# Self-attention value products in two lots of 256 queries, and a last half filled with small pieces of the cross-attention's work

### Which function is being tuned?

```python
x = x + proj(mha(ada_ln_q(x), ada_ln_kv(ctx)))     # first cross-attention, 64 keys
xn = ada_ln(x, t_emb, ln1)
x = x + mha(xn, xn, xn, sa)                        # self-attention, 1024 keys
x = x + mha(x, u, u, ca)                           # second cross-attention, 64 keys
xn = ada_ln(x, t_emb, ln2)
x = x + (gelu(xn @ ffn_w1 + ffn_b1) @ ffn_w2 + ffn_b2)
```

### Which lines change?

The value products of a step (12 of 16 in a half, `whole` tells the others) are made in two lots of 256 queries, one behind each of the step's two pairs of scores. The first pair of scores of step 0 that a half used to begin with is issued before the last value products of the half before (`begin_half`). In the last half the first unit's work is cut into pieces of a few matmuls, one after each pair of scores (`start_last`), and VectorE, not ScalarE and GpSimd, takes its transposes and queries. The second unit's output projection, transposes, queries and scores move from the MLP of the first unit to its cross-attention. The normalised self-attention of a unit with `c == 0` goes to `xT` and not to `outT` or `selfT`.

```diff
--- before.py
+++ after.py
@@ -218,7 +218,11 @@
 
         def self_out(c, b):
 
-            return outT[b] if (c, b) == UNITS[0] else selfT
+            return xT[:, :, b] if c == 0 else selfT
+
+        def high_rows(n, b):
+
+            return n * 2 * DB - (DB if n > NC else 0)
 
         def token_rows(c, b, first=0, n=QB):
...
 
@@ -603,14 +608,12 @@
                 for c in range(NC):
                     store_sums(NG - 1, b, c)
                     invert_sums(c, b)
-                    if (c, b) == (1, 0):
-                        low_cross(0, 0)
-                    elif (c, b) == (0, 1):
+                    if (c, b) == (0, 1):
                         bias_cross(0, 0)
             for i, (c, b) in enumerate(UNITS):
                 after = UNITS[i + 1] if i + 1 < len(UNITS) else None
                 root(px, c, b)
-                if after:
+                if i > 0 and after:
                     low_cross(*after)
                 low_rows(p4, "hT_high", "hT_low", c, b)
...
+            def product(out, left, right, n, m):
+
+                k, d = m // n, m % n
+                l, r = PRODUCTS[k]
+                return nc.tensor.matmul(out, left(l, d), right(r, d), start=(m == 0), stop=(m == len(PRODUCTS) * n - 1))
+
+            def project_part(w, b, k0, done, low, first, last):
+
+                for m in range(first, last):
+                    o, j = m // (len(PRODUCTS) * DB), m % (len(PRODUCTS) * DB)
+                    if o == 0 and j == 2 * DB:
+                        pe.wait_ge(*low)
+                    mm = product(bank(b, k0 + o), lambda l, d: w[:, l, d, o * P:(o + 1) * P],
+                                 lambda r, d: xT[:, r, b, d, :], DB, j)
+                    if j == len(PRODUCTS) * DB - 1:
+                        mm.then_inc(done[b], 1)
+
+            def project_rows_part(src, w, b, k0, done, i, first, last):
+
+                for m in range(first, last):
+                    mm = product(bank(b, k0 + i // 2)[:, (i % 2) * D:(i % 2 + 1) * D],
+                                 lambda l, d: src[:, l, d, i * P:(i + 1) * P], lambda r, d: w[:, r, d, :], DB, m)
+                if i % 2 and last == len(PRODUCTS) * DB:
+                    mm.then_inc(done[b], 1)
+
             def project(w, b, k0, done, low):
 
...
                             for h in range(2):
@@ -897,6 +925,22 @@
                                  qs[b][rows, j // 2, ch * CH:(ch + 1) * CH],
                                  start=True, stop=True).then_inc(sa_st_full, 1)
 
+            def whole(s):
+
+                return s % TB in (0, TB - 1)
+
+            def weigh_part(half, b, s, part):
+
+                ch, kb = s // TB, s % TB
+                if part == 0:
+                    pe.wait_ge(sa_exp_done, half * STEPS * HG + (s + 1) * HG)
+                cols = slice(part * CH // 2, (part + 1) * CH // 2)
+                for j in range(HG):
+                    last = nc.tensor.matmul(ps[32 * j:32 * j + 32, 3, cols], v_grp[:, b, kb, j, :],
+                                            probs[:, (s % 2) * HG + j, cols], start=False, stop=False)
+                if part == 1:
+                    last.then_inc(sa_pv_done, 1)
+
             def weigh(half, b, s):
 
                 ch, kb = s // TB, s % TB
@@ -923,14 +967,23 @@
                     return (half + 1, n) if ahead >= 1 else None
                 return (half + 2, n - QT) if ahead >= 2 else None
 
+            def begin_half(half, b, ahead):
+
+                for i in range(2):
+                    score(half, b, 0, 2 + i)
+                    if ahead >= 2:
+                        if i == 0:
+                            begin_tile(half + 1, LEAD)
+                        tile_chunk(LEAD, i)
+
             def attend_group(g, b, ahead, following, beside=None):
 
 
                 half = g * NB + b
                 for s in range(STEPS):
                     for k in range(2):
-                        if k == 1 and s > 0:
-                            weigh(half, b, s - 1)
+                        if (s, k) == (0, 0):
+                            continue
                         at = tile_of(half, s, k, ahead)
                         if k == 1 and s == STEPS - 1 and following is not None:
                             await_stack(*following)
@@ -945,11 +998,20 @@
                                 if i == 0:
                                     begin_tile(*at)
                                 tile_chunk(at[1], i)
+                        if beside is not None:
+                            beside(2 * s + k - 1)
+                        if s > 0 and whole(s - 1):
+                            if k == 0:
+                                weigh(half, b, s - 1)
+                        elif s > 0 and (k == 0 or s != TURN_STEP):
+                            weigh_part(half, b, s - 1, k)
                     if s == TURN_STEP and ahead >= 1:
                         pe.wait_ge(sa_exp_done, half * STEPS * HG + TURN_SLOT - 2)
                         turn_maxima(half + 1)
-                    if beside is not None:
-                        beside(s)
+                    if s == TURN_STEP:
+                        weigh_part(half, b, s - 1, 1)
+                if following is not None:
+                    begin_half(half + 1, following[1], ahead)
                 weigh(half, b, STEPS - 1)
 
             def turn_maxima(a):
@@ -981,6 +1043,7 @@
                 rows = stack_rows(HEADS[i] % 2, 0, ROWS_M)
                 nc.tensor.matmul(ps[:, score_bank(i), :], ks[0][rows, HEADS[i] // 2, 0:P],
                                  qs[0][rows, HEADS[i] // 2, 0:CH], start=True, stop=True).then_inc(sa_st_full, 1)
+            begin_half(0, 0, 2)
             with pe.Fori(0, NG - 1) as g:
                 attend_group(g, 0, 2, (g, 1))
...
@@ -1029,51 +1092,71 @@
                     elif f < HF and i == QB - 1:
                         last.then_inc(p4["hid_used"], 1)
 
-            def start_last(s):
-
-                if s == 3:
+            def start_last(n):
+
+                if n == 0:
                     pe.wait_ge(sa_max_done, HALVES * QT)
                     pe.wait_ge(sa_maxT_ready, HALVES)
                     pe.wait_ge(w_split, 2 * 8)
-                    out_self(0, 0)
-                elif s == 5:
-                    turn_cross(0, 0)
-                elif s == 8:
-                    query_cross(0, 0)
-                elif s >= STEPS - QB:
-                    pe.wait_ge(kbd_ready, 3)
-                    scores(px, NC, 0, (s - (STEPS - QB),))
+                    pe.wait_ge(p4["outT_ready"][0], DB)
+                if n < 2 * QB:
+                    at = n % 2 * len(PRODUCTS)
+                    project_rows_part(self_out(0, 0), w_out[:, 0], 0, 0, p4["so_full"], n // 2, at, at + len(PRODUCTS))
+                elif n in (2 * QB + 1, 2 * QB + 2):
+                    d = n - 2 * QB - 1
+                    pe.wait_ge(p4["x2_ready"][0], 2)
+                    for i in range(QB):
+                        last = nc.tensor.transpose(bank(0, d)[:, i * P:(i + 1) * P],
+                                                   token_rows(0, 0)[:, i, d * P:(d + 1) * P], ident[:])
+                    last.then_inc(px["xT_full"][0], 1)
+                elif QUERY_AT <= n < QUERY_AT + 8:
+                    at = n - QUERY_AT
+                    if at == 0:
+                        pe.wait_ge(px["xT_high"][0], high_rows(NC, 0) + DB)
+                    project_part(w_out[:, 1], 0, 2, px["q_full"], (px["xT_low"][0], (NC + 1) * DB),
+                                 (at * 3 + 1) // 2, (at * 3 + 4) // 2)
+                elif SCORES_AT <= n < SCORES_AT + 2 * QB:
+                    at = n - SCORES_AT
+                    if at == 0:
+                        pe.wait_ge(kbd_ready, 3)
+                    scores(px, NC, 0, (at // 2,), (at % 2,))
 
             attend_group(NG - 1, 0, 1, (NG - 1, 1))
             attend_group(NG - 1, 1, 0, None, start_last)
             pe.wait_ge(vbd_ready, 2)
             shift(px, NC, 0)
-            for d in range(DB):
-                weights(px, NC, 0, d * PB, (d + 1) * PB)
-                attend(px, 1, NC, 0, d)
+            weights(px, NC, 0, 0, PB)
             pe.wait_ge(sa_exp_done, HALVES * STEPS * HG)
+            out_self(0, 1)
+            attend(px, 1, NC, 0, 0)
+            weights(px, NC, 0, PB, PB + 2)
+            turn_cross(0, 1)
+            weights(px, NC, 0, PB + 2, NP)
+            attend(px, 1, NC, 0, 1)
             for ch in range(NC):
                 pe.wait_ge(sums_taken[ch], HALVES)
+            query_cross(0, 1)
             out_cross(0, 0)
+            scores(px, NC, 1, range(2))
             for i, (c, b) in enumerate(UNITS):
                 former = UNITS[i - 1] if i > 0 else None
                 after = UNITS[i + 1] if i + 1 < len(UNITS) else None
                 n, e = (after[0] + NC, after[1]) if after else (None, None)
                 if former:
                     mlp_out(*former, 6)
```

(100 more changed lines are left out.)

### What does the profiler show before the change?

One profiled execution on the slowest core, in us unless ns is written; L12 is line 12 of the kernel. 1 busy time (PEld: TensorE's weight loads), 2 busy tenths in 40 slices (PEclk: granted clock), 3 DMA queues, 4 the chain that ended last, 5 costly groups with the idle time before them and its releaser, 6 DMA issues.

```text
span 826.2 us, 12637 instructions
## 1 busy us (share of the span) xinstructions
PE 741.9 (90%) x4382; PEld 425.3 (51%) x4382; DVE 608.4 (74%) x847; ACT 421.8 (51%) x753; POOL 149.2 (18%) x144
## 2 busy tenths in 40 slices
PE   4889999888999999999999999988886999998987
PEld 4866656773343333333333333323445777686667
DVE  7849897758988989898898868823237767697653
ACT  1234334330047878777777867775641543514521
POOL 6433210224430000000000005001101405004020
PEclk9879999995569999999999979997897999999989
DMA  8400002258551332415150505010211000000000
GB/s 262 147 1 1 2 1 85 77 190 229 111 129 52 96 86 77 104 57 118 36 135 28 136 29 129 15 68 2 74 60 53 1 1 27 1 2 26 2 25 27
DMA packets 25439, 55.73 MB, mean 67 GB/s; under 512 B 4114, under 2 KB 11460, under 8 KB 23860
## 3 DMA queue, kind: packets, MB, share of 16 engines
q1 hardware_dynamic: 22788, 47.62, 21.2%
q0 software_dynamic: 2608, 7.54, 2.9%
HBM read 27.42 MB, written 14.81 MB: 51 GB/s over the span
## 4 chain that ended last, share of the span: by engine, by line
PE 64%; DVE 15%; ACT 11%; issue 3%; DMA 3%; POOL 2%; SPq 1%; POOLq 0%; ACTq 0%; DVEq 0%
PE ps L896 16%; PE ps L910 16%; PE ps L641 11%; ACT probs L1704 8%; PE ps L695 6%; PE ps L876 4%; PE ps L1023 3%; DVE negmax_g L1474 3%; DVE negmax L1184 3%; PE ps L697 2%; DMA x_tok<-in_x_dram 2%; PE ps L672 2%; POOL xT L501 2%; DVE tmp L1212 2%; PE ps L706 2%
## 5 line engine op out<-in xcount | busy, mean ns | idle before, releaser
L1474 DVE TENSOR_REDUCE negmax_g<-ps 128x1 f32<-128x1024 f32 x256 | 302.2, 1219 | 47.3 <-PE ps L876 45.5
L1704 ACT ACTIVATE probs<-ps 128x512 f32<-128x512 f32 x512 | 265.6, 606 | 133.0 <-PE ps L896 79.7
L896 PE MATMUL ps<-qs,ks 50*128 50x512 f32 x510 | 195.4, 469 | 23.4 <-ACT probs L1704 18.1
L876 PE MATMUL ps<-ka,qa 48*128 48x512 f32 x448 | 184.8, 486 | 0.8 <-DVE negmax_g L1474 0.8
L896 PEld LDWEIGHTS ps<-qs,ks 50*128 50x128 f32 x510 | 85.6, 191 | 186.1 <-ACT probs L1704 152.8
L910 PE MATMUL ps<-probs,v_grp 128*32 128x512 f32 x1024 | 141.8, 627 | 0.0
L876 PEld LDWEIGHTS ps<-ka,qa 48*128 48x128 f32 x448 | 78.0, 194 | 12.4 <-DVE negmax_g L1474 5.8
L1212 DVE RECIPROCAL tmp<-ps 128x512 f32<-128x512 f32 x16 | 53.7, 3355 | 41.1 <-PE ps L709 41.1
L695 PE MATMUL ps<-qT,kbd 128*128 128x512 f32 x192 | 61.4, 446 | 1.5 <-ACT maxT L1611 1.4
L551 POOL DMA_DIRECT2D att_sums<-sums x16 | 8.8, 551 | 293.6 <-ACT sums L1711 293.6
L501 POOL TENSOR_TENSOR xT<-xh,xT 128x512 fp32r<-128x512 f32 x32 | 40.3, 1281 | 101.5 <-ACT xh L1589 93.0
(11 more groups left out here) (177 smaller groups left out, 830.7 us busy)
## 6 DMA issues: line engine op xcount, KB each, us to landing
qs<-qa SPq DMA_DIRECT2D x14, 384.0 KB, 6.4
ks<-ka SPq DMA_DIRECT2D x14, 384.0 KB, 7.3
q_parts<-parts SPq DMA_DIRECT2D x8, 512.0 KB, 3.7
k_parts<-parts SPq DMA_DIRECT2D x8, 512.0 KB, 4.9
att_sums<-sums POOLq DMA_DIRECT2D x16, 256.0 KB, 2.7
qa<-q_parts SPq DMA_DIRECT2D x28, 128.0 KB, 3.0
ka<-k_parts SPq DMA_DIRECT2D x28, 128.0 KB, 2.7
x_tok<-in_x_dram SPq DMA_DIRECT2D x4, 512.0 KB, 10.8
```

Of the source, the lines that this page charges most:

```text
L876: mm = nc.tensor.matmul(ps[:, 4 + 2 * h + k, :], q_at[rows, slot, q * P:(q + 1) * P], k_at[rows, slot, k * CH:(k + 1) * CH], start=True, s ...
L896: nc.tensor.matmul(ps[:, score_bank(u), :], ks[b][rows, j // 2, kb * P:(kb + 1) * P], qs[b][rows, j // 2, ch * CH:(ch + 1) * CH], start=Tr ...
L1474: nc.vector.tensor_reduce(negmax_g[:, h * QT // 2 + at:h * QT // 2 + at + 1], ps[:, 4 + 2 * h:6 + 2 * h, :].rearrange("p a n -> p (a n)"), ...
L1704: nc.scalar.activation(probs[:, (s % 2) * HG + heads_of(half)[i], :], ps[:, score_bank(u), :], ACT.Exp, scale=SCALE).then_inc(sa_exp_done, 1)
```

### How fast was the old version?

| what | value |
|---|---|
| time, median of 3 (lowest to highest) | 830.23 us (827.48 to 833.33) |
| profiled execution: its own time, its span | 827.82 us, 826.2 us |
| busy: PE, DVE, ACT, POOL | 741.9, 608.4, 421.8, 149.2 us |
| value products (L910): one of 128x512 | 617 ns median, 1024 records |
| exponentials of the self-attention (L1704) | 606 ns mean, 512 |
| maxima of the self-attention (L1474) | 1219 ns mean, 256, two in a step |
| stretch 400 to 440 us: PE, DVE, ACT busy | 37.85, 34.89, 31.43 us |
| stretch 620 to 640 us: PE, DVE, ACT busy | 12.61, 15.59, 2.80 us |
| stretch 660 to 700 us: PE, DVE, ACT busy | 38.16, 27.03, 17.96 us |

### What did the forecast say?

The prediction took the self-attention loop to be bound by a chain of waits of 2.61 us a step, not by ScalarE or VectorE. Its sum was 830 + 21 - 3 - 8 = 840 us, range 811 to 858 us.

### Did it help?

Change in run time: +8.0%.

| | before | after |
|---|---|---|
| time, median of 4 (lowest to highest) | 831.78 us (827.48 to 836.8) | 903.74 us (891.62 to 909.84) |
| profiled execution: its own time, its span | 827.82 us, 826.2 us | 891.62 us, 890.0 us |
| busy in the span: PE, DVE, ACT | 741.9, 608.4, 421.8 us | 781.5, 620.9, 417.2 us |

The change made the kernel slower by 8%: the ratio is 1.0801, with a 95% interval of 1.0741 to 1.0861. Two of the four executions after (907.47 and 909.84 us), in which TensorE was granted the low clock for longer, are left out of this ratio, which so stands for some 67 us and not for the 72 us between the medians.

A forecast was written before the change was run, and what follows sets the result against it.

The forecast's parts named there:

- That a step would be slower, and by which wait: Self-attention loop: ScalarE may begin the next step only when the second lot is done; chance 0.45 for slower by over 1%.
- The size of the round: Self-attention loop, 12 steps of seven halves: a round of 2.86 us, 0.25 us more, +21 us in all.
- The borders of the halves: Next half's second pair of scores ahead of last value products: about 0.44 us at each of seven borders, -3 us.
- The end: Behind the last half: second unit's output and query projections leave the chain, with vector and scalar work between, perhaps -8 us.
- The last half: Last half of the self-attention: its filler is the same work in smaller pieces, on the same round, 0 us.
- The other side: Self-attention loop: both lots hide behind exponentials, a step about 2.5 us, time 810 us; chance 0.33 for faster by over 1%.

### Why the direction was right and the size wrong

**The main cause.** The change costs 8.0% because its second lot of value products is on ScalarE's way. ScalarE overwrites, in the next step, the set of probabilities that this lot reads, and the lot now stands behind two more scores in TensorE's queue. A step of the self-attention grew from 2.61 to 3.10 us; in the profiled executions 84 such steps make 41 of the 63.8 us by which the span grew. Given a third set of probabilities, with the lots left where they are, a step took 2.46 us and the kernel 837.55 us, 1.2% above the kernel before. With the value products in one lot again it took 831.0 us, with both lots side by side in the old place 831.2 us: no difference from the kernel before that can be measured.

The Trainium skill's page "Perfetto Trace Analysis" says under "Optimization Strategy" that the same gap coming back on an engine that should be full can mean too few buffers. The trace agrees: ScalarE's gap of 1.03 us before each step of the loop went with the third set, except at the borders of the halves.

**That a step would be slower, and by which wait: right.** The prediction forecast slower, with a chance of 0.45, and built the new round out of the rows of before in their right order. The round in the trace after is that one, link by link.

**The size of the round: the step that failed.** The prediction counted "0.65 + 0.50 + 0.50 (first lot) + two scores with their tiles + 0.50 (second lot) + some 0.05", 2.86 us. Exponential, score and the two scores (0.42 + 0.23 us) came as said. The lots took 0.57 and 0.61 us, not half of 1.00 us each, and the hand-over to ScalarE 405.36 - 405.25 = 0.11 us, where some 0.05 us was counted: the wait for the value products and that for the score are now passed one after the other. That makes 3.10 us, 0.49 us more a step where 0.25 us was said, and 12 steps x 7 halves x 0.49 us = 41 us where 21 us was said. The prediction's sum was 21 - 3 - 8 = +10 us, and the span grew by 63.8 us. Of the 54 us between, these 20 us are the largest part; a low clock and a stop of TensorE make 16.6 us, the borders of the halves some 9 us, the end 5 us.

The 0.50 us came from halving the eight matmuls' 1.00 us. This holds only while the lots follow each other: side by side, sixteen short ones took 1.00 us. Between scores a lot took 0.57 us, so two of them 0.14 us more. The other 0.04 us of the second lot stand where ScalarE waits for a lot's end; with the value products in one lot, eight of 512 columns took 1.04 us there in place of 1.00 us. The scores use 48 to 50 rows and 128 columns of the array, the value products 128 rows and 32 columns, so lots that stand apart bring one more change of shape into a step. The Trainium skill's page "TensorEngine Tiling (Array Packing)" says under "Key Properties" that a change of tiling mode drains TensorE. The trace fits this, with 0.14 us for one more change; no run changed the shape alone, so that the shape is the reason isn't shown.

**The borders of the halves: wrong in sign.** The prediction took 3 us off in all, as the next half's second pair of scores goes ahead of the last value products. With the value products in one lot, so that the borders are seen alone, a half took 44.32 us against 43.47 us, 0.85 us more; for seven borders that is an estimated 6 us. One of the scores put ahead waits for the next half's first exponential, so the last value products wait for it too, and ScalarE waits 1.12 us for the sums in place of 0.18 us. Together with the 12 steps' 5.9 us this accounts for 6.7 of the 7.29 us that a half has grown; the rest, some 0.5 us, lies in the three steps from the one in which the maxima of the coming half are turned: they took 3.36, 3.58 and 3.35 us in place of 3.10 us, where before only one of them was longer, 3.10 us in place of 2.61 us.

**The clock: not in the sum.** In the profiled execution after, some 12 us of the seven halves' 67.6 us stand beside TensorE at 1.2 GHz (granted clock 0.50 from 474 to 508 us), and 4.5 us beside a stop of TensorE of 3.8 us and the low clock behind it. Ahead of the longer stretch TensorE was busy for 8.91 us of 10 (460 to 470 us). The kernel before fell to 0.55 in 480 to 490 us, with TensorE busy for 8.99 us of 10 ahead of it. The mean granted clock over the span was 0.889 to 0.913 in four executions after, 0.912 to 0.935 in 19 of before, 0.913 to 0.941 in 10 with the value products in one lot again, and 0.921 to 0.948 in 10 with the lots side by side. With the third set of probabilities it was 0.907 to 0.919 in four, though a step there was shorter than before. So the lower clock doesn't go with the length of the round alone, and what brings it stays open.

**The end: -8 us said, -3.3 us measured.** The prediction let the second unit's output projection leave the chain, at "half of 4.93 us". Both parts of that were wrong. The row of 24 matmuls is one projection, that of the first unit, at a low clock (0.78 in 620 to 640 us before); with the value products in one lot again the same 24 took 3.08 us. The second unit's projection ran from 631.91 us, beside VectorE's work and outside the chain. Moved, it came into the chain: its 24 matmuls are in it with 2.81 us ahead of the first unit's value products, and VectorE's taking of the second unit's transposes lies with 2.40 us between the first unit's two normalisations. The second unit's query projection did leave the chain, as said. The work that was to fill gaps of TensorE stands in part ahead of what the first unit waits for.

**The last half: 0 said, +0.3 us measured.** This is a sum of parts, and the granted clock in it was 0.95 against 0.88 before. With the value products in one lot again, at nearly the clock of before (0.89), the last half took 60.3 us against 57.4 us. The small pieces alone gained nothing either, and the trace of that run shows where they lose: the first piece, a projection, now stands in step 0 of the half and not behind step 3, and there TensorE waited 5.9 us for the first unit's normalised self-attention (`xT`), against 0.9 us before. In the change itself, where the halves ahead were longer, this wait doesn't show (0.08 us).

**The other side.** The prediction's way to a faster kernel, that both lots hide and a step falls to about 2.5 us, is what the third set brought (2.46 us). In the change itself neither lot could hide, as the set of probabilities wasn't free.

### What carries over to other kernels?

Before a long product is split around other work, follow what its last part releases: a part put later in an in-order queue holds the buffer that it reads for longer, and with two buffers the writer stands. Then either the order stays or there is a third buffer. Work that is put ahead in such a queue also brings its own waits with it, as the next half's scores did at the borders (ScalarE's wait 0.18 to 1.12 us) and the first small piece in the last half (0.9 to 5.9 us). And a piece that is halved doesn't take half the time where it stands alone; take the price of a change of tile shape from a row in which one stands alone.

### What was not expected of the hardware?

- Sixteen value products of 256 columns take 1.00 us in a row, the same as eight of 512 columns: more instructions and weight loads cost nothing here. Apart, eight of 256 take 0.57 us up to the next score, and 0.61 us where ScalarE waits for their end.
- At 1.2 GHz (granted clock 0.50) a step of the changed loop took 4.76 us, against 3.10 us at 2.4 GHz, though the exponential still took 0.60 us. The chain of waits after, 474 to 486 us, has these rows:

```profile
480.00 0.60 ACT probs L1823
480.61 0.04 issue
480.65 0.79 PE ps L924
...
481.45 1.01 PE ps L939 x8
...
484.76 0.60 ACT probs L1823
```
